# Norm scale and shift moved into ScalarE's PSUM copies, slot numbers carried in the node tensor's rows, and waits per PSUM bank in the first pass

## The diff under test

It has three parts. The gains and shifts of the two norms are applied by ScalarE in the copy that takes the turned rows from PSUM (the channels lie on partitions there); the bias products in `NodeLayers`, `gat_out` and `gcn_mid` go, and in `NodeLayers` one copy of 512 columns becomes two of 256. The slot numbers are scattered into a spare column of the rows of `x1`, now 264 wide, and arrive with the rows that `project_edges` gathers anyway, so that the 196 reads of `gat_in` go. In the first pass `product_z` and `product_a` wait for single banks or pairs of them, and the residual sum is done in two halves.

```diff
-        x1, x3 = dram("x1", (NP, D)), dram("x3", (NP, D))
+        x1, x3 = dram("x1", (NP, RW)), dram("x3", (NP, D))
+        ln_gain, ln_shift = keep("ln_gain", [P, 2, 2]), keep("ln_shift", [P, 2, 2])
...
+                    act.wait_ge(aux_set, 5)
+                    act.dma_start(x1.rearrange("(p t) c -> p t c", p=P)[:, :, D:RW], aux1[:, :, :]).then_inc(aux_stored, 16)
...
-                        out=node_tab_d[:, :], out_offset=bass.IndirectOffsetOnAxis(ap=t["scatter_idx"][:, c:c + 1], axis=0),
-                        in_=row[:, c, :], in_offset=None, bounds_check=NP - 1, oob_is_err=False).then_inc(written[n % 7], 16)
+                        out=x1[:, :], out_offset=bass.IndirectOffsetOnAxis(ap=t["scatter_idx"][:, c:c + 1], axis=0),
+                        in_=row[:, c, :], in_offset=None, element_offset=D, bounds_check=NP - 1, oob_is_err=False).then_inc(written[n % 7], 16)
...
+                            dve.wait_ge(landed[s], 16 * GE * (k + 1))
+                            nc.vector.tensor_copy(t["loc"][:, bass.ds((2 * k + s) * GE, GE)], rows[:, s, :, D].bitcast(I32)).then_inc(placed, 1)
...
-                        sp.dma_start(over_nodes(x1)[:, bass.ds(g * GN, GN), :], x1_out[:, b, :, :]).then_inc(x1_stored[b], 16)
+                        sp.dma_start(over_nodes(x1)[:, bass.ds(g * GN, GN), 0:D], x1_out[:, b, :, :]).then_inc(x1_stored[b], 16)
...
-                        upto(pe, b_taken, k, GN * (g - 6), GN * NG)
                         for j in range(GN):
+                            upto(pe, b_taken, k, GN * (g - 7) + j + 1, GN * NG)
                             nc.tensor.matmul(ps_h[:, j, 0:D], ones3[:, :], bias3["b2"][:, 0:D], start=True, stop=False)
                             for c in range(2):
                                 last = nc.tensor.matmul(ps_h[:, j, 0:D], zt[:, s, c, j * P:(j + 1) * P], w2[:, c, :], start=False, stop=c == 1)
-                        last.then_inc(z_made, 1)
+                            if j % 2 == 1:
+                                last.then_inc(z_made, 1)
...
-                        upto(pe, r1_done, k, g + 5, NG)
...
                         for j in range(GN):
+                            if j % 2 == 0:
+                                upto(pe, r1_done, k, 2 * (g + 4) + j // 2 + 1, 2 * NG)
...
-                        nc.vector.tensor_tensor(x_in[:, b, :, :], ps_h[:, :, 0:D], x_in[:, b, :, :], ALU.add).then_inc(r1_done, 1)
+                        for h in range(2):
+                            dve.wait_ge(z_made, 2 * g + h + 1)
+                            nc.vector.tensor_tensor(x_in[:, b, 2 * h:2 * h + 2, :], ps_h[:, 2 * h:2 * h + 2, 0:D], x_in[:, b, 2 * h:2 * h + 2, :],
+                                                    ALU.add).then_inc(r1_done, 1)
...
-                        if bias is not None:
-                            nc.tensor.matmul(buf[:, j * D:(j + 1) * D], ones3[:, :], bias3[bias][:, 0:D], start=True, stop=False)
...
+                def flatten_scaled(dst, src, layer):
+                    W = self.M * P
+                    for c in range(2):
+                        last = nc.scalar.activation(dst[:, c, :], src[:, c * W:(c + 1) * W], ACT.Identity,
+                                                    bias=ln_shift[:, layer, c:c + 1], scale=ln_gain[:, layer, c:c + 1])
+                    return last
...
-                    flatten(self.t6[:, g % 2, :, :], ps_t[0]).then_inc(self.flat6, 1)
+                    flatten_scaled(self.t6[:, g % 2, :, :], ps_t[0], 0).then_inc(self.flat6, 1)
...
-                    flatten(self.t7[:, g % 2, :, :], ps_t[1]).then_inc(self.flat7, 1)
+                    flatten_scaled(self.t7[:, g % 2, :, :], ps_t[1], 1).then_inc(self.flat7, 1)
...
-                        straight(SG, [(lambda k, u: find_step(pool, U * k + u), 0), (add_bias, 0)], U)
-                        find_end(pool)
+                        in_slots(pool, SG, [(add_bias, 0)], U)
...
+                        elif kind in ("gat_out", "gcn_mid"):
+                            layer = 0 if kind == "gat_out" else 1
+                            for c in range(2):
+                                last = nc.scalar.activation(vt[:, s, c, :], ps_t[s][:, c, :], ACT.Identity,
+                                                            bias=ln_shift[:, layer, c:c + 1], scale=ln_gain[:, layer, c:c + 1])
+                            last.then_inc(flat, 1)
...
-        slot_pass("gat_out", "gat_out", {"h": h2b[NP:NP + EP, 0:D], "x2": x2_in}, {"x3": x3_in, "h_out": h3a[NP:NP + EP, :]}, w6, "c6")
+        slot_pass("gat_out", "gat_out", {"h": h2b[NP:NP + EP, 0:D], "x2": x2_in}, {"x3": x3_in, "h_out": h3a[NP:NP + EP, :]}, w6, None)
...
-        slot_pass("gcn_mid", "gcn_mid", {"h": h3a[NP:NP + EP, :], "x3": x3_in}, {"x4": x4_in, "h_out": h3b[NP:NP + EP, :]}, w7, "c7")
+        slot_pass("gcn_mid", "gcn_mid", {"h": h3a[NP:NP + EP, :], "x3": x3_in}, {"x4": x4_in, "h_out": h3b[NP:NP + EP, :]}, w7, None)
```

More of the change, by code:

```diff
@@ L111, in build @@
         edge_pair = dram("edge_pair", (EP, 4), I32)
-        node_tab_d = dram("node_tab_d", (NP, 2), I32)
         sums = dram("sums", (SUM_ROWS, D))
@@ L134, in build @@
         ones3 = keep("ones3", [3, P], BF16)
-        bias3 = {n: keep(f"bias3_{n}", [3, RW], BF16) for n in ("b2", "fc", "c6", "c7", "bp")}
-        fc_all, gat_all, b6_all, b7_all, c6_all, c7_all, bp_all = (
-            keep(n, [P, D]) for n in ("fc_all", "gat_all", "b6_all", "b7_all", "c6_all", "c7_all", "bp_all"))
+        bias3 = {n: keep(f"bias3_{n}", [3, RW], BF16) for n in ("b2", "fc", "bp")}
+        fc_all, gat_all, b6_all, b7_all, bp_all = (
+            keep(n, [P, D]) for n in ("fc_all", "gat_all", "b6_all", "b7_all", "bp_all"))
         gat_bias = keep("gat_bias", [P, 2])
+        ln_gain, ln_shift = keep("ln_gain", [P, 2, 2]), keep("ln_shift", [P, 2, 2])
         eps = keep("eps", [P, 1])
@@ L191, in phase, with weights @@
             return st
-        def weights(ph, made, ps_ww, ps_r, ps_c):
+        def weights(ph, made, ps_ww, ps_c):
             w0t, w1 = ph.sb("w0t", [P, 2, D]), ph.sb("w1", [P, 2, D])
@@ L203, in weights @@
             b1_col = ph.sb("b1_col", [P, 2])
-            g_col = ph.sb("g_col", [P, 2, 2])
-            ln_col = ph.sb("ln_col", [P, 2, 2])
-            ln_cols = ph.sb("ln_cols", [P, 2, 2, P])
             raw3 = {n: ph.sb(f"raw3_{n}", [3, D]) for n in ("b2", "fc", "bp")}
-            w6t, w7t = ph.sb("w6t", [P, 2, D]), ph.sb("w7t", [P, 2, D])
             part = ph.sb("part", [3, 3, D])
@@ L212, in weights @@
             dve_steps = ph.sem("dve_steps")
-            cols_ready = ph.sem("cols_ready")
             products, ww1_made = ph.sem("products"), ph.sem("ww1_made")
@@ L227, in weights @@
                 (wa[:, :, 0:D], chunks(a["L2_W1"])), (wb[:, :, 0:D], chunks(a["L2_W2"])),
-                (w6t[:, :, :], chunks(a["L3_W6t"])), (w7t[:, :, :], chunks(a["L3_W7t"])),
+                (w6[:, :, :], chunks(a["L3_W6t"])), (w7[:, :, :], chunks(a["L3_W7t"])),
                 (wp[:, :, :], chunks(a["L3_Wpt"])),
@@ L235, in weights @@
                 (b1_col[:, :], a["L0_b1"]),
[L236 to L239, removed]
+                (ln_gain[:, 0, :], a["L3_ln6_g"]),
+                (ln_gain[:, 1, :], a["L3_ln7_g"]),
+                (ln_shift[:, 0, :], a["L3_ln6_b"]),
+                (ln_shift[:, 1, :], a["L3_ln7_b"]),
                 (raw3["b2"][:, :], spread(a["L0_b2"], 3)), (raw3["fc"][:, :], spread(a["L1_bias"], 3)),
@@ L264, in pe_part @@
                 last.then_inc(products, 1)
[L266 to L271, removed]
             def dve_part(dve):
@@ L275, in dve_part @@
                 dve.wait_ge(loaded, 16 * (len(loads) + 1))
[L276 to L280, removed]
                 st.then(nc.vector.memset(ones3[:, :], 1.0))
@@ L289, in dve_part @@
                 st.then(nc.vector.tensor_tensor(mlp_bias[:, :], ps_c[:, 0:2], b1_col[:, :], ALU.add))
-                dve.wait_ge(products, 3)
-                st.then(nc.vector.tensor_copy(c6_all[:, :], ps_r[:, 0, 0:D]))
-                st.then(nc.vector.tensor_copy(c7_all[:, :], ps_r[:, 1, 0:D]))
                 dve.sem_inc(ww1_made, 1)
@@ L306, in dve_part @@
                         attend(w[:, k, D + 4:RW], w[:, k, 0:D], rows[d], 4)
-                    for l, (dst, src) in enumerate(((w6, w6t), (w7, w7t))):
-                        st.then(nc.vector.tensor_scalar(dst[:, k, :], src[:, k, :], g_col[:, l, k:k + 1], None, ALU.mult))
                 attend(v_e[0:64, 0:AUX], we[0:64, :], rows["attn_e"], 8, slice(0, 64))
@@ L327, in dve_part @@
                     in_three(n, raw3[n][:, :])
-                in_three("c6", c6_all[0:3, :])
-                in_three("c7", c7_all[0:3, :])
                 dve.sem_inc(made, 1)
@@ L392, in sort @@
                 pair_loaded, paired, pair_stored = ph.sem("pair_loaded"), ph.sem("paired"), ph.sem("pair_stored")
-                aux = ph.sb("aux", [P, NT, AUX])
```

(61 more changed lines are left out.)

## The computation

```python
def _layer_norm(x, g, b):
    mu = jnp.mean(x, axis=-1, keepdims=True)
    var = jnp.mean(jnp.square(x - mu), axis=-1, keepdims=True)
    return (x - mu) * jax.lax.rsqrt(var + EPS) * g + b

def _block(x, edge_index, edge_weight, g, bln, W, b):
    h = _layer_norm(x, g, bln)
    h = _gcn_conv(h, edge_index, edge_weight, W, b)     # h @ W.T, then weighted sums over edges
    h = jax.nn.relu(h)
    return x + h

x = _block(x, edge_index, edge_weight, ln6_g, ln6_b, W6, b6)
x = _block(x, edge_index, edge_weight, ln7_g, ln7_b, W7, b7)
```

## Baseline

| stretch | us | PE busy | DVE busy | ACT busy | POOL busy | PE clock | DMA share | GB/s |
|---|---|---|---|---|---|---|---|---|
| first pass, 1100 to 2640 | 1540 | 1396.30 | 1229.54 | 1171.04 | 982.08 | 0.99 | 0.68 | 222 |
| gat_in, 3820 to 4215 | 395 | 270.04 | 220.60 | 211.17 | 335.60 | 0.86 | 0.70 | 251 |
| gat_f (first), 4240 to 4640 | 400 | 390.04 | 293.87 | 264.16 | 267.03 | 1.00 | 0.77 | 252 |
| gat_s (first), 4715 to 5165 | 450 | 359.13 | 351.05 | 206.92 | 237.01 | 0.83 | 0.59 | 197 |
| gat_out, 6330 to 6725 | 395 | 307.76 | 356.20 | 327.22 | 115.13 | 0.85 | 0.84 | 308 |
| gcn_mid, 7046 to 7430 | 384 | 310.50 | 305.92 | 220.06 | 0.00 | 0.88 | 0.93 | 324 |

### Its profile

How to read it: one execution, slowest core, us unless ns; L and a number is a source line. 1 busy time by engine, 2 the same in 40 slices (tenths; PEclk the granted TensorE clock), 3 DMA queues, 4 the chain that set the end, 5 groups by cost and what they waited for, 6 DMA issues and landing times. The chain is left out here.

```text
span 8166.7 us, 104388 instructions
## 1 busy us (share of the span) xinstructions
PE 5797.9 (71%) x26988; PEld 4310.8 (53%) x26988; DVE 5054.1 (62%) x12843; ACT 4095.7 (50%) x8982; POOL 4390.0 (54%) x3698
## 2 busy tenths in 40 slices
PE   0894079888999799377679777899676680384087
PEld 0783057666776577255556555776454450252054
DVE  6100368777778311786557778557787983574398
ACT  0352357777777422244556544566443783354233
POOL 0757676666665467255876455136354326203677
PEclk9997589999999888688889888899887885696588
DMA  4674666666666455365767565777565875795586
GB/s 57 204 241 153 201 198 224 221 218 220 223 219 212 160 198 193 123 206 183 261 238 253 180 209 195 267 275 251 166 210 189 318 287 184 256 335 206 204 311 240
DMA packets 751453, 1774.27 MB, mean 217 GB/s; under 512 B 159564, under 2 KB 345170, under 8 KB 750766
## 3 DMA queue, kind: packets, MB, share of 16 engines
q1 hardware_dynamic: 574366, 1505.15, 52.4%
q0 software_dynamic: 126016, 255.86, 11.3%
q10 hardware_dynamic: 50768, 9.83, 1.0%
HBM read 894.27 MB, written 884.01 MB: 218 GB/s over the span
## 5 line engine op out<-in xcount | busy, mean ns | idle before, releaser
L1560 POOL DMA_INDIRECT first_got<-sums,first_xw_in x392 | 404.1, 1031 | 427.1 <-PE first_ps_t L1586 313.4
L1125 DVE SCALAR_TENSOR_TENSOR sum_run<-sum_run,not_first_d,sum_rows 128x256 f32<-128x256 f32 x588 | 359.1, 611 | 351.1 <-ACT sum_rows L1095 321.1
L1632 PE MATMUL first_ps_h<-wa,first_at 128*128 128x264 f32 x1568 | 384.5, 400 | 98.9 <-DVE first_x_in L1745 79.9
L1038 POOL DMA_INDIRECT sum_rows<-h3b,loc x196 | 192.6, 983 | 485.5 <-POOLq L177 426.1
L1621 PE MATMUL first_ps_h<-w,first_zt 128*128 128x256 f32 x1568 | 450.4, 410 | 0.0
L1893 PE MATMUL gat_f_node_h<-w,nodes_t 128*128 128x256 f32 x1536 | 441.6, 410 | 0.0
L1893 PE MATMUL gat_s_node_h<-w,nodes_t 128*128 128x256 f32 x1080 | 393.8, 499 | 0.0
L1632 PEld LDWEIGHTS first_ps_h<-wa,first_at 128*128 128x128 f32 x1568 | 299.1, 196 | 164.1 <-issue 73.8
L1146 PE MATMUL sum_carry<-sum_run,carry_mat_d 128*128 128x256 f32 x6 | 3.0, 602 | 538.2 <-DVEq L1128 538.2
L1644 PE MATMUL first_ps_h<-wb,first_bt 128*128 128x264 f32 x1568 | 368.5, 389 | 6.4 <-ACT first_h2a_out L1705 5.0
L1472 ACT ACTIVATE nodes_o<-nodes_x,nodes_ln_o_nm,nodes_ln_o_rs 128x256 f32<-128x256 f32 x392 | 213.5, 596 | 306.2 <-DVE nodes_ln_o_nm L1465 306.2
(11 more groups left out here) (478 smaller groups left out, 18645.3 us busy)
## 6 DMA issues: line engine op xcount, KB each, us to landing
sums<-sum_run SPq DMA_DIRECT2D x112, 896.0 KB, 4.1
x<-first_x_out SPq DMA_DIRECT2D x196, 512.0 KB, 6.9
first_xw_in<-xw SPq DMA_DIRECT2D x98, 528.0 KB, 4.6
h2a<-first_h2a_out SPq DMA_DIRECT2D x98, 528.0 KB, 7.8
h2b<-first_h2b_out SPq DMA_DIRECT2D x98, 528.0 KB, 5.7
project_x<-in_x SPq DMA_DIRECT2D x98, 512.0 KB
xw<-project_rows SPq DMA_DIRECT2D x98, 512.0 KB, 3.1
first_x_in<-in_x SPq DMA_DIRECT2D x98, 512.0 KB, 5.9
```

The costliest lines, as they stand in the source:

```text
L1125: st.then(nc.vector.scalar_tensor_tensor(run[:, s, j, :], prev, t["not_first"][:, g * GE + j:g * GE + j + 1], rows[:, u, j, 0:D], ALU.mult ...
L1560: nc.gpsimd.indirect_dma_start(out=got[:, b, j, :], out_offset=None, in_=sums[:, :], in_offset=bass.IndirectOffsetOnAxis(ap=xw_in[:, b, j, ...
L1632: last = nc.tensor.matmul(ps_h[:, j, 0:RW], at[:, s, c, j * P:(j + 1) * P], wa[:, c, :], start=c == 0, stop=c == 1)
```

## Timing with the edit

Run time stayed within half a per cent, up by 0.34%.

The kernel after takes 8196.06 us (median of 18 runs) against 8166.79 us before (18 runs of the same series): a ratio of 1.0034, 95% interval 1.0026 to 1.0042. The profiled execution has a span of 8200.1 us, 33.4 us more than before. The prediction had 20 us saved.

What follows compares the result with a forecast made beforehand. Different parts were taken to bind in different stages: GpSimd then transfers in gat_in, TensorE's waits in the first pass, the VectorE-ScalarE loop in gat_f. Terms -85 - 45 + 90 + 20 gave 20 us saved: 8148 us, range 8075 to 8225.

Steps and rivals of the forecast that it cites:

- 20 us saved: Whole kernel: gains and losses of all stages sum to 20 us saved, 8148 us; chance of faster 0.51.
- the loss in gat_f: gat_f: ScalarE's longer flattening copies lengthen a slot by some 0.95 us, 90 us lost over 96 slots.
- the gain of the first pass: First pass: half of TensorE's residual wait and most of its last-bank wait go, 45 us saved.
- that of gat_in: gat_in: without GpSimd's table reads the transfers set the pace, 395 us becoming about 306, counted as 85 us saved.
- The rest: Other stages: summing stages lose 20 us, gat_out and gcn_mid unchanged, project_edges costs 5, the shorter start saves 5.
- which engine pair sets the pace of gat_f: gat_f: VectorE and ScalarE wait for each other in nearly every slot, with both flattening copies between; TensorE only looks full.
- the wait for the last bank's copy: First pass: TensorE's 42.2 us wait for the last bank's copy should mostly go.
- the wait for the residual: First pass: half of TensorE's 79.9 us wait for the residual sum should go.
- the 324 GB/s of another stage: gat_in: its 99 MB would move at gcn_mid's 324 GB/s instead of 251, taking about 306 us.
- a loss in the stages that sum over edges: Summing stages: VectorE's scan hides most of the longer copies, leaving 20 us lost.
- gat_out and gcn_mid would not change: gat_out is bound by VectorE and gcn_mid by transfers, not by bias products, so no change.
- strongest way to the other side: gat_in held by its store loop at 350 us, first pass gains 15, 110 lost: about 8220 us; slower given 0.32.

## Afterwards

### Why the prediction was wrong

**The main cause.** The change made the kernel 0.3% slower because of ScalarE's copies of the turned rows in the node layers, which cost 131 us in the two stages that fetch rows (gat_f). With the gains and shifts put back into weights and bias products, and the other two parts kept, the kernel took 8084.75 us, 1.2% less than before. In those stages ScalarE and VectorE hand each other the work once in a slot, and the copies lie on that path. Three terms of the prediction's sum failed: the loss in gat_f was put 41 us too low, the gain of the first pass 38 us too high and that of gat_in 32 us too high. The rest came out 58 us better than forecast, so the total was missed by only 53 us between the profiled executions, and part of that is luck.

**Right: which engine pair sets the pace of gat_f.** The prediction said that TensorE, though busy for 390.04 of 400 us, is not the limit, that the loop from the end of VectorE's slot over ScalarE's copies to VectorE's next sum is, and that the bias products give nothing back. With plain copies and no bias products the two stages took 428.8 and 432.2 us, and 427.6 and 433.9 before. TensorE's clock is not behind it either: with GpSimd's bias sum left out 43 of 47 slots of the first of these stages took 9.16 to 9.18 us, at granted clocks from 0.82 to 1.00.

**Mis-sized: the loss in gat_f.** 90 us were forecast, 131 measured (64.7 and 66.5). The copies themselves were priced well: two of 512 columns take 1.06 us in a slot, four of 256 with scale and bias 1.92, and the slot grew from 8.44 to 9.29 us, 82 us in 96 slots. Missing was a second effect of the new timing. VectorE's second bias sum went from 790 to 1355 ns, because it now often falls on GpSimd's sum: in one slot 4400.15 to 4402.24 us on VectorE around 4400.40 to 4401.67 on GpSimd. The growth is 0.565 us in 96 slots, 54 us by this count: 82 + 54 = 136 against 131. With GpSimd's sum left out VectorE's took 658 ns and the stages were 35 and 42 us shorter, more than 54 us together, in part because collisions that the kernel before had are gone too. The Trainium skill, SBUF — State Buffer, section Who interferes with whom, has a VectorE instruction with two SBUF inputs contend with a GpSimd instruction that reads SBUF. The trace agrees: 658 ns alone, 2.09 us when they meet.

**Mis-sized, by a cause that the prediction did not have: the first pass.** 45 us were forecast as saved there, 7 measured. The finer waits can give more than was forecast: with VectorE's loop moved by 108 instructions the first pass took 1612.8 us, 59 less than before. They give it by the residual sum in halves; with the sum whole again the pass took 1662.9 us. The sum of waits was not the way to price this: the wait for the last bank's copy (42.2 us) went, as forecast, but the wait for the residual, which should halve, was 91.3 us in 1500 with the loop moved and 79.9 before. What took the gain away: the change made a round of that loop 352 instructions long instead of 334, and VectorE in the kernel after idles for 6.8 us at the start of each, with 83 packets on the instruction queue where there were 21. The same 352 instructions idle when they start at the 1378th, the 1404th or the 1441st instruction of VectorE's in the trace, and not at the 1485th. That cost is 52 us (1664.7 to 1612.8). The Trainium skill, Runtime: NRT & Kernel Launch, section Instruction fetch mechanics, has code held in two blocks of 256 instructions, and a taken branch out of them wait for a fetch of its target. The trace agrees in kind; that its block size gives just these places was fitted to them, with one free offset, and not measured by itself.

**Mis-sized: gat_in.** 85 us were forecast for this first of the stages that redo the slots' rows, 52.8 measured. GpSimd's table reads filled the stretch before (335.60 us busy of 395), and without them the stage got shorter. The step that failed is what comes next: the sum let the transfers run at the 324 GB/s of another stage, and they ran at 295. ScalarE waits there for stores: 105.6 us for that of x2, and with four buffers for x2 66.5 us for that of h2a instead, at 352.1 us. Whether the stage is held by the rate of the transfers, by their delay or by the engines' own chain stays open; the stretch differs by 23 us between runs of the same code.

**Wrong: a loss in the stages that sum over edges.** 20 us were forecast as lost there to the longer copies, and nothing was lost. The stretches that hold the two gat_s took 522.0 and 479.5 us before and 517.6 and 478.6 after, and the one from the first pass to gat_in, which holds sum1, 1098.8 us both times. That gat_out and gcn_mid would not change was about right: from the start of gat_out on, six traces with this code are 2 to 22 us shorter than the kernel before.

**Wrong in sign.** 20 us saved were forecast, 29 lost measured (8196.06 against 8166.79). The two largest costs that the prediction did not have are the sums that collide (some 50 us) and the refetch of the loop (52 us). Taking away either one turned the sign in the runs: 8156.95 us with the loop moved, against 8174.09 before on the same chip; and 8135.92 us, one run, with GpSimd's sum left out, though that kernel also has less to do. The prediction's strongest way to the other side, about 8220 us, had 45 us saved in gat_in, 15 in the first pass and 110 lost in all. It came near the first two (52.8 and 7) and gave no cause for a weak first pass; that gat_in is held by its own stores is not shown.

### What to carry to other kernels

Two engines that wait for each other once in every slot are a loop, whatever a third engine's busy share says: work moved from the busiest engine into that loop cost its full length here. A longer instruction also moves everything behind it, so look at which sums of VectorE and GpSimd then fall together. An edit that adds a few instructions to a long loop can make each round begin with a wait for its own code; look for idle time that waits for nothing at the first instruction of each round, and for more packets on the instruction queue, and test by shifting the code by two different amounts.

### What the runs showed of the hardware that was not expected

- Where a loop's code lies decided over 6.8 us of idle time at the start of its rounds: 52 us in the first pass, for the same 352 instructions, taken away by 108 memsets in front.
- A VectorE sum of 128x512 with two operands in SBUF takes 658 ns where GpSimd's sum is left out, and 2.09 us when GpSimd's sum of 1.27 us starts 0.25 us after its recorded start.
- TensorE's granted clock in gat_f was 1.00 before (2.4 GHz throughout), and 0.89 after and 0.97 with plain copies and no bias products (2.4 GHz with stretches at 1.2). The length of the stage did not follow it: 427.6, 492.3 and 428.8 us, and without GpSimd's sum single slots took the same 9.17 us at 0.85 and at 1.00.
